# Routing tokens to expert tiles by an indirect scatter through device memory, with each tile's sums moved into the next tile

**Trace summary.** How to read it: one execution, slowest core, us unless ns; L and a number is a source line. 1 busy time by engine, 2 the same in 40 slices (tenths; PEclk the granted TensorE clock), 3 DMA queues, 4 the chain that set the end, 5 groups by cost and what they waited for, 6 DMA issues and landing times.

```text
span 1793.6 us, 27918 instructions
## 1 busy us (share of the span) xinstructions
PE 1634.6 (91%) x10956; PEld 1177.3 (66%) x10956; DVE 662.2 (37%) x1227; ACT 528.0 (29%) x1070; POOL 202.5 (11%) x351
## 2 busy tenths in 40 slices
PE   6999999999999999989888899999998958757998
PEld 3876676767775777544575677777776544335887
DVE  5245543454445444447572101010011153353333
ACT  3244533453345344433330111111112052231001
POOL 5111411141114211000200000000000021030000
PEclk9999999989999999999888899999999968856999
DMA  4112201130113011330024175775772001000232
GB/s 199 30 26 71 72 19 26 48 94 19 26 25 124 19 25 25 113 142 1 0 113 193 69 275 219 262 276 213 269 275 110 0 1 71 1 1 1 97 150 94
DMA packets 35821, 169.92 MB, mean 95 GB/s; under 512 B 6664, under 2 KB 6792, under 8 KB 20368
## 3 DMA queue, kind: packets, MB, share of 16 engines
q1 hardware_dynamic: 35728, 168.56, 26.3%
HBM read 150.71 MB, written 1.05 MB: 85 GB/s over the span
## 4 chain that ended last, share of the span: by engine, by line
PE 87%; DVE 7%; ACT 3%; issue 2%; DMA 1%; POOL 0%; SPq 0%; DVEq 0%; ACTq 0%
PE ps L1675 9%; PE ps L1685 8%; PE ps L1395 8%; PE ps L1470 8%; PE ps L1424 7%; PE ps L1425 7%; PE ps L1426 7%; PE ps L1387 6%; PE ps L1461 5%; PE ps L1655 5%; PE ps L1481 4%; PE ps L1666 2%; PE ps L1810 2%; DVE row_max L1302 1%; ACT probs L678 1%
## 5 line engine op out<-in xcount | busy, mean ns | idle before, releaser
L978 DVE TENSOR_REDUCE negmax<-ps 128x1 f32<-128x1024 f32 x128 | 151.2, 1220 | 71.5 <-PE ps L1461 71.4
L1675 PEld LDWEIGHTS ps<-arena,w1q 128*128 128x128 f32 x1408 | 163.9, 193 | 12.1 <-issue 11.3
L1675 PE MATMUL ps<-arena,w1q 128*128 128x128 f32 x1408 | 164.2, 277 | 0.0
L1470 PEld LDWEIGHTS ps<-ident,probs 128*128 128x128 f32 x1024 | 113.2, 145 | 75.9 <-issue 75.5
L1470 PE MATMUL ps<-ident,probs 128*128 128x128 f32 x1024 | 159.8, 291 | 0.1
L1685 PE MATMUL ps<-arena 128*128 128x512 f32 x352 | 156.5, 592 | 0.0
L986 DVE COPY probsT<-ps 128x512 f32<-128x512 f32 x128 | 87.9, 687 | 182.5 <-PE ps L1470 182.1
L1424 PE MATMUL ps<-w_hi,ctx_hi 128*128 128x256 f32 x512 | 149.4, 292 | 5.9 <-DVE V L970 5.2
L678 ACT ACTIVATE probs<-ps,negmax 128x1024 f32<-128x1024 f32 x128 | 141.6, 1114 | 18.5 <-PE ps L1470 18.5
L1426 PE MATMUL ps<-w_hi,ctx_lo 128*128 128x256 f32 x512 | 144.8, 283 | 0.0
L1425 PE MATMUL ps<-w_lo,ctx_hi 128*128 128x256 f32 x512 | 144.8, 283 | 0.0
(11 more groups left out here) (237 smaller groups left out, 2513.4 us busy)
## 6 DMA issues: line engine op xcount, KB each, us to landing
w1q<-in_w SPq DMA_DIRECT2D x44, 1026.0 KB, 5.5
arena<-in_w SPq DMA_DIRECT2D x44, 1024.0 KB, 7.4
ctx_raw<-in_ctxT SPq DMA_DIRECT2D x16, 1024.0 KB, 4.9
K_rows<-K_tile SPq DMA_DIRECT2D x256, 64.0 KB, 2.0
arena<-in_wg SPq DMA_DIRECT2D x11, 512.0 KB, 3.6
arena<-in_wu SPq DMA_DIRECT2D x11, 512.0 KB, 4.4
arena<-in_wd SPq DMA_DIRECT2D x11, 512.0 KB, 5.3
arena<-in_w_xbc SPq DMA_DIRECT2D x1, 2560.0 KB, 11.8
```

The source lines that it names most:

```text
L978: ins = dve.tensor_reduce(negmax[:, i % 2, 1 + c:2 + c], ps[:, 2 * c:2 * c + 2], AX.XY, ALU.max)
L1470: ins = pe.transpose(ps[:, 4 + q % 2, (c % 4) * P:(c % 4 + 1) * P], probs[:, c * P:(c + 1) * P], ident[:])
L1675: ins = pe.matmul(ps[:, q % 2, m * P:(m + 1) * P], w1q[q][:, k * FQ + m * P:k * FQ + (m + 1) * P], xg[:, k], start=(k == 0), stop=(k == KD ...
```

**Old kernel.**

| | before |
|---|---|
| time, median of 3 runs | 1791.29 us (1785.65 to 1791.68) |
| profiled execution: its time, its span | 1795.42 us, 1793.6 us |
| TensorE matmul busy | 1634.6 us, 91% |
| TensorE weight load busy | 1177.3 us, 66% |
| VectorE, ScalarE, GpSimd busy | 662.2, 528.0, 202.5 us |
| chain that ended last | PE 87%, DVE 7%, ACT 3%, issue 2%, DMA 1% |
| bytes moved by DMA | 169.92 MB, mean 95 GB/s |

**Reference program.**

```python
def _L0_ffn_ref(x, gate_w, gate_b, expert_bias, w1, b1, w2, b2):
    top_idx = jnp.argmax(jnp.einsum('bsd,ed->bse', x, gate_w) + gate_b + expert_bias, axis=-1)
    for e in range(8):                       # w1[e]: 512 x 2048, w2[e]: 2048 x 512
        mask = (top_idx == e)[..., None].astype(x.dtype)
        h = jax.nn.relu(jnp.einsum('bsd,df->bsf', x, w1[e]) + b1[e])
        out = out + mask * (jnp.einsum('bsf,fd->bsd', h, w2[e]) + b2[e])

def _L1_ffn_ref(hidden_states, gate_w, w_gate, w_up, w_down):
    logits = x @ gate_w.T
    rw, sel = jax.nn.sigmoid(jnp.max(logits, -1)), jnp.argmax(logits, -1)
    for e in range(8):                       # w_gate, w_up: 256 x 512, w_down: 512 x 256
        xs = x * (rw * (sel == e))[:, None]
        out = out + (xs @ w_up[e].T) * jax.nn.silu(xs @ w_gate[e].T) @ w_down[e].T

x = x + cross_attention(layernorm(x), ctx)   # first block; then a state-space block
x = x + _L0_ffn_ref(layernorm(x), ...)       # third; then two small attentions
x = x + _L1_ffn_ref(layernorm(x), ...)       # last
```

**Patch.** Before the token loop of an expert block, GpSimd writes all tokens by four indirect DMA stores (128 rows of 2 KB each) to their slots in a buffer in device memory, `tokens_at`; the two buffers are filled with zeros in the first attention stage, by 24 stores of 256 KB from the SyncE queue. Tile 0 still gathers by products. Every further tile loads its 128 rows (256 KB) and TensorE turns them with four transposes. In the second block `xn` is multiplied by the token's weight beforehand, which `pick` did before. `combine` of a tile moves into the next tile: in the first block behind the second hidden quarter, in the second block between gate/up and down. It thus runs 12 times per block, the first time on zeros.

```diff
         slot_diag = part(43, B, P)
+        rows_in = part(43, D)
+        zeros = overlay("zeros", 84 * KB, [P, D])
+        slot_int = overlay("slot_int", 182 * KB + 128, [P, B], mybir.dt.int32)
+        tokens_at = [nc.dram_tensor(f"tokens_at{n}", ((TILES + 1) * P, D), F32, kind="Internal").ap() for n in range(2)]
         b2 = part(44, D, dt_p=E)
 ...
                 move_k(NZB + i, 1, i)
+            sp.wait_ge(zeros_made, 1)
+            for to in tokens_at:
+                for t in range(TILES + 1):
+                    sp.dma_start(to[t * P:(t + 1) * P], zeros[:]).then_inc(zeros_stored, 16)
             with sp.Fori(0, B - 1) as b:
 ...
+            def token_rows(l, t):
+
+                wait_in_loop(gathered[l], t)
+                src = tokens_at[l].rearrange("(t p) d -> t p d", p=P)
+                src = src[t] if isinstance(t, int) else src[bass.ds(t, 1)].rearrange("o p d -> (o p) d")
+                sp.dma_start(rows_in, src).then_inc(rows_in_loaded[l], 16)
+
             def tile_loads(t, e):
+                token_rows(0, t)
                 for q in range(4):
                     wait_in_loop(h_written, t * 4 + q + 1)
                     wait_in_loop(quarter_done, t * 4 + q + 1)
                     quarter_loads(e, q)
+            sp.wait_ge(scattered[0], 16 * B)
+            tiles2.wait_read(sp, "slot_row")
             with sp.Fori(1, E) as t:
                 tile_loads(t, t)
             sp.wait_ge(experts_known[0], 1)
             with sp.Fori(E, TILES) as t:
                 tile_loads(t, sp.value_load(expert_int[0:1, bass.ds(t - E, 1)], min_val=0, max_val=E - 1))
+            token_rows(0, TILES)
             sp.wait_ge(h_written, 4 * TILES + 4)
 ...
-            with sp.Fori(0, E // 2) as i:
+            for n in range(2):
+                sp.wait_ge(down_done, n + 1)
+                small_loads(n, n)
+            sp.wait_ge(scattered[1], 16 * B)
+            tiles3.wait_read(sp, "slot_row")
+            token_rows(1, 1)
+            with sp.Fori(1, E // 2) as i:
                 for n in range(2):
+                    token_rows(1, i * 2 + n)
                     wait_in_loop(down_done, i * 2 + n + 1)
                     small_loads(n, i * 2 + n)
             sp.wait_ge(experts_known[1], 1)
             for t in range(E, TILES):
+                token_rows(1, t)
                 sp.wait_ge(down_done, t + 1)
                 small_loads(t % 2, sp.value_load(expert_int[0:1, t - E:t - E + 1], min_val=0, max_val=E - 1))
+            token_rows(1, TILES)
             for b in range(B):
 ...
         def _(pool):
+            def scatter_tokens(l):
+
+                pool.wait_ge(zeros_stored, 2 * (TILES + 1) * 16)
+                pool.wait_ge(slot_known[l], 1)
+                for b in range(B):
+                    pool.indirect_dma_start(tokens_at[l], bass.IndirectOffsetOnAxis(ap=slot_int[:, b:b + 1], axis=0),
+                                            xn[:, b], None).then_inc(scattered[l], 16)
+
             def near_diagonal(m, start, keep, fill, pattern, channel, made, count):
 ...
             queries(1, 0, 1, 2 * NZB)
+            pool.wait_ge(w_split, 2)
+            pool.memset(zeros[:], 0.0).then_inc(zeros_made, 1)
+            pool.wait_ge(zeros_made, 1)
             with pool.Fori(0, B - 1) as b:
 ...
                                        ALU.mult).then_inc(sm_scaled, 1)
+            scatter_tokens(1)
 ...
                 dve.tensor_copy(onehot[:].rearrange("p b e -> p (b e)"), gat[:, 1]).then_inc(onehot_ready[l], 1)
+                if l:
+                    for b in range(B):
+                        ins = dve.tensor_scalar(xn[:, b], xn[:, b], topv[:, 1, b:b + 1], None, ALU.mult)
+                    last_step(ins)
                 bank = tiles.bank("rank")
 ...
                 step(dve.tensor_scalar(slot[:], slot[:], E * P - 1.0, None, ALU.add))
+                dve.wait_ge(dve_step, steps[0])
+                dve.tensor_copy(slot_int[:], slot[:]).then_inc(slot_known[l], 1)
 ...
                 for b in range(B):
-                    ins = dve.tensor_scalar(pick[:, b], count[:], slot[:, b:b + 1], topv[:, 1, b:b + 1] if l else None,
-                                            ALU.is_equal, *((ALU.mult,) if l else ()))
+                    ins = dve.tensor_scalar(pick[:, b], count[:], slot[:, b:b + 1], None, ALU.is_equal)
                 ins.then_inc(pick_ready[l], 1)
 ...
                 put_tile(l)
-
-            def next_pick(l, t):
-                dve.wait_ge(gathered[l], t + 1)
-                dve.wait_ge(pick_ready[l], t + 1)
-                dve.tensor_scalar(slot[:], slot[:], -float(P), None, ALU.add).then_inc(tile_step[l], 1)
-                dve.wait_ge(tile_step[l], t * 2 + 1)
-                pick_tile(l)
+                for y in (y_hi, y_lo):
+                    ins = dve.tensor_scalar(y[:], xn[:, 0], 0.0, None, ALU.mult)
+                ins.then_inc(y_written[l], 1)
+
+            def next_put(l, t):
+
+                dve.wait_ge(combined[l], t + 1)
+                dve.tensor_scalar(own[:, 0:1], own[:, 0:1], float(P), None, ALU.add).then_inc(tile_step[l], 1)
+                dve.wait_ge(tile_step[l], t + 1)
+                put_tile(l)
             def tile_output(l, t):
-                dve.wait_ge(combined[l], t + 1)
                 dve.tensor_copy(y_hi[:], ps[:, 2]).then_inc(y_rounded[l], 1)
                 dve.wait_ge(y_rounded[l], t + 1)
                 dve.tensor_tensor(y_lo[:], ps[:, 2], y_hi[:].bitcast(F32), ALU.subtract).then_inc(y_written[l], 1)
-                dve.wait_ge(combined[l], t + 2)
-                dve.wait_ge(put_ready[l], t + 1)
-                dve.tensor_scalar(own[:, 0:1], own[:, 0:1], float(P), None, ALU.add).then_inc(tile_step[l], 1)
-                dve.wait_ge(tile_step[l], t * 2 + 2)
-                put_tile(l)
-
+
+            step(dve.tensor_scalar(own[:, 0:1], own[:, 0:1], -float(P), None, ALU.add))
             first_tile(tiles2, 0)
             step(dve.tensor_reduce(csum[:].rearrange("p k b -> p b k"),
                                    csum_blk[:].rearrange("p (b n) k -> p b k n", b=B), AX.X, ALU.add))
             dve.sem_inc(csum_ready, 1)
             with dve.Fori(0, TILES) as t:
-                next_pick(0, t)
+                next_put(0, t)
                 dve.wait_ge(quarter_done, t * 4 + 8)
 ...
             def small_expert(t):
-                next_pick(1, t)
                 dve.wait_ge(g_sig, t + 1)
 ...
                    .then_inc(hu_ready, 1)
+                next_put(1, t)
                 dve.wait_ge(down_done, t + 3)
 ...
             small_expert(TILES - 1)
+            dve.wait_ge(combined[1], TILES + 1)
             for b in range(1, B, 2):
 ...
-            def gather(l, t, chunks=range(KD)):
-
-                pe.wait_ge(pick_ready[l], t + 1)
-                for k in chunks:
+            def gather(l):
+
+                pe.wait_ge(pick_ready[l], 1)
+                for k in range(KD):
                     for b in range(B):
                         ins = pe.matmul(ps[:, 3, k * P:(k + 1) * P], xn[:, b, k * P:(k + 1) * P], pick[:, b],
                                         start=(b == 0), stop=(b == B - 1))
-                if k == KD - 1:
-                    ins.then_inc(gathered[l], 1)
+                ins.then_inc(gathered[l], 1)
+
+            def turn_tokens(l, t):
+
+                pe.wait_ge(rows_in_loaded[l], t * 16)
+                for k in range(KD):
+                    ins = pe.transpose(ps[:, 3, k * P:(k + 1) * P], rows_in[:, k * P:(k + 1) * P], ident[:])
+                ins.then_inc(gathered[l], 1)
             def combine(l, t):
-                pe.wait_ge(y_written[l], t + 2)
+                pe.wait_ge(y_written[l], t + 1)
                 pe.wait_ge(put_ready[l], t + 1)
 ...
             slot_product(tiles2, 0)
-            gather(0, 0)
+            gather(0)
 ...
                         hidden(t, q + 1)
+                    else:
+                        turn_tokens(0, t + 1)
+                    if q == 0:
+                        combine(0, t)
                     project(t, q)
-                gather(0, t + 1)
-                combine(0, t)
+            combine(0, TILES)
             pe.wait_ge(xg_ready[0], TILES + 1)
 ...
                     ins.then_inc(gu_tile, 1)
-                gather(1, t + 1, range(2))
-                pe.wait_ge(y_written[1], t + 1)
+                turn_tokens(1, t + 1)
+                combine(1, t)
                 pe.wait_ge(hu_ready, t + 2)
                 for m in range(IB):
                     ins = pe.matmul(ps[:, 2], huF[:, m], wd[n][:, m], start=(m == 0), stop=(m == IB - 1))
                 ins.then_inc(down_done, 1)
-                gather(1, t + 1, range(2, KD))
-                combine(1, t)
             with pe.Fori(0, TILES // 2) as i:
                 for n in range(2):
                     small_expert(i * 2 + n, i, n)
             small_expert(TILES - 1, TILES // 2, 0)
+            combine(1, TILES)
```

(11 more changed lines are left out.)

**Estimate beforehand.** TensorE was taken to bound both expert loops. Gathers turned into transposes gave 61 us, less 7 for combines and waits, 2 routing, 3 scatter and 3 zero stores: 46 us, so 1745 us, range 1731 to 1770.

**Outcome.** Change in run time: -3.5%.

| | before | after |
|---|---|---|
| time, median of 4 runs | 1788.47 us (1779.72 to 1791.68) | 1722.91 us (1722.07 to 1723.82) |
| profiled execution: its time, its span | 1795.42 us, 1793.6 us | 1722.56 us, 1720.8 us |
| TensorE matmul busy | 1634.6 us | 1557.9 us |
| TensorE instructions | 10956 | 10356 |

The ratio is 0.9645 with a 95% interval of 0.962 to 0.9669: 59 to 68 us less, 66 us by the medians.

A forecast was written before the change was run, and what follows sets the result against it.

The forecast's parts named there:

- allowances: Both blocks and first stage: VectorE's routing about 1 us per block, 3 us of scatter exposure, 3 us for the zero stores.
- the price of a turning: Expert loops, TensorE: four transposes replacing a gather cost a quarter of sixteen products of the same shape, about 1.0 us.
- the gathers' term: Expert loops: eleven gathers per block become four transposes each, removing 32 us per block, 64 us in all, counted as 61.
- The price of a gather: Expert blocks, TensorE: twelve gathers take 46.5 us in the first and 49.3 us in the second, 3.9 to 4.1 us each.
- A discount of 3 us for overlap: Expert loops: 64 us removed was counted as 61, since the first instructions of a group overlap less.
- The forecast window of 11.4 us: Second block: scatter and first row load must land within first gather, residual products and first gate/up, 4.1 + 3.6 + 3.7 us.
- The 7 us against the gain: Per block: one more combine, about 1.7 us, and an end wait for two roundings, some 1.6 us; together 7 us.
- the danger named: Second block: indirect stores over 15 us apiece, rows some 50 us late, about 1800 us; slower by over 0.5% given 0.04.

**Why the prediction was wrong in its size.**

The prediction said that TensorE bounds both expert loops, so that what leaves it leaves the end. It put 61 us to the gathers that become turnings, took off 7 us for two extra combinations and two exposed waits and 8 us as allowances (VectorE's routing 2, the scatter 3, the zero stores 3), and so came to 46 us and 1745 us. The kernel took 1722.91 us, 65.6 us less than before by the medians, and below the range.

**The main cause of the gain: 22 gathers of sixteen products became 22 turnings of four transposes.** In steady tiles a gather held TensorE for 3.49 us and a turning for 0.44 us in the first loop and 0.35 us in the second. The tile periods fell from 33.42 to 30.31 us and from 10.72 to 7.55 us: 11 x 3.11 + 11 x 3.17 = 69 us. With the gathers kept and all else moved as in the change, the periods were again 33.43 and 10.71 us and the time 1.0039 times that of before (1.001 to 1.0068): the move of each tile's sums into the next tile earned nothing alone.

**The step that failed is the price of a turning.** It was taken as a quarter of a gather, 1.0 us, because four transposes stand for sixteen products of one shape. In the trace a float32 product is two matmul instructions and a float32 transposition only one: 768 for 384 products of the gathers, 88 for 88 transposes. So a turning is an eighth of a gather, 3.49 / 8 = 0.44 us. With the same rows turned by four ordinary products against the identity, a turning took 0.89 us and the periods grew to 30.75 and 8.03 us. The Trainium skill, Perfetto Trace Analysis, section Transposes, tells to use a transpose and not a standard matmul for a logical transposition; these runs agree, 0.44 us against 0.89 us. Both counts stood in the profile before: 384 instructions for the 192 products of a block's gathers, and 1024 instructions for the 1024 transposes of the attention probabilities.

This step left out some 13 us (0.56 us in eleven tiles and 0.65 us in eleven), and it was by luck that the gathers' term came out only 8 us short. The price of a gather, 3.9 us at the least, was a mean over all twelve of a block; in it were the slow first one (in the second block 6.2 us, at a granted clock of 0.56) and the tail of each merged run, which the next products overlap (3.73 us busy, 3.49 us held). That put in 0.4 us too much 22 times, 9 us. A discount of 3 us for overlap, from 64 to 61 us, did not show. 61 + 13 - 9 + 3 is 68 us, and the periods give 69 us.

**The allowances were not needed.** The scatter was fully hidden: an indirect store of 128 rows held GpSimd for about 1.0 us and landed in 2.8 us (medians of eight), and the four were issued within 5 us. In the second block 16.8 us passed from the integer slots (1615.45 us) to the first turning (1632.24 us), which had no idle time ahead of it. The forecast window of 11.4 us was short in two ways: it began with the first gather, though 3.7 us passed before that started (1619.13 us), and it priced that gather at 4.1 us, where it took 6.2 us at a granted clock of 0.57. The zero stores alone, added to the kernel before, gave a ratio of 1.0014 (0.9986 to 1.0042): no gain, and at most a small cost. The routing, from its last counting products on TensorE to the first gather, took 9.99 us instead of 9.85 us in each block. So the 8 us of allowances and the 8 us by which the gathers' term was too small are the 16 us by which the sum from the rows, 69 - 7 = 62 us, exceeds the forecast 46 us.

**What held.** The 7 us against the gain are as measured: an extra combination of 1.9 us and an exposed wait of 1.51 us in each block. Weights arrived in time in the shorter tiles: the list of TensorE's waits names no load in either loop, though the queue moved 275 GB/s in the first one. That the end would follow TensorE was right (84% of the chain that ended last); the danger named, indirect stores of over 15 us each, did not come.

**What the sum of 62 us leaves.** The medians differ by 65.6 us, and 62 us lie inside the interval of 59 to 68 us. The two profiled spans differ by 72.8 us. Of that, 7.5 us lie in the first attention stage, which the change hardly touches: its last value product started at 782.8 us before, at a granted clock of 0.97, and at 775.3 us after, at 0.99. With the zero stores alone it started at 780.7 us, and in the kernel with gathers kept and without zero stores at 774.8 us; it goes with the clock of the execution and not with the stores. Why the clock dips more in some executions was not tried. The other 65.3 us are 3 us above the sum; where these lie was not followed up.

**The move of the sums is what kept the gain whole.** The long gather had hidden the two roundings of a tile's output on VectorE, and a turning of 0.44 us can't. With the combination put back at the end of its own tile, TensorE waited 1.07 us for the roundings in every tile of both blocks and another 0.5 us ahead of the down products in the second, the periods were 31.65 and 9.67 us, and the time 1757.89 us (1751.83 to 1765.39), 28 us (15 to 38) less than the kernel before on the same chip. The change thus works as a pair: the move alone brings nothing, and the scatter and the turning alone about half.

**What to carry to other kernels.**

Count the engine's instructions for each operation before pricing one form by another: in float32 a transposition here cost half of a product of its shape, so that replacing a one-hot gather over four groups of 128 tokens by a scatter through memory and transposes left an eighth of the TensorE time. Look for the cheaper form in the profile that you already have; here it stood there. When a long step leaves an in-order engine, list what it had been hiding for the engines beside it, and move the dependent work at the same time. Price a repeated step from one steady repetition in the timeline and not from a group's mean, which has the slow first one in it.

**What the runs showed of the hardware that had not been expected.**

- A float32 transposition of 128 x 128 is one TensorE instruction with a weight load of 141 ns; a float32 product of that shape is two, with weight loads of 192 ns each. Four in a row held TensorE for 0.44 us and 0.89 us in the first expert loop.
- An indirect store of 128 rows of 2 KB held GpSimd for 0.96 to 1.17 us and landed within 2.7 to 3.7 us.
- The 24 zero stores kept the SyncE queue busy for 16 us (88.81 to 104.86 us) between two moves of keys, and TensorE's idle time ahead of the products with the keys was 7.9 us in all, against 7.6 us before.
- Ahead of the second expert loop TensorE was busy for 8.9 of 16 us (1600 to 1616 us) at a granted clock of 0.52, near the lower of its two levels, 1.2 GHz, and the first gather, at 0.57, took 6.2 us instead of 3.5 us; this added 2.7 us to the time in which the scatter could hide.
